# A graph attention layer on one core: the row epilogue of the block before is moved earlier in the block

### What does this kernel compute?

```python
h = relu(layernorm(x))
x_tan = logmap0(h)                        # arctanh(norm) * h / norm
e = leaky_relu(x_tan @ a[:128] + (x_tan @ a[128:]).T, 0.2)
attention = softmax(where(adj > 0, e, -9e15), axis=1)
y = attention @ x_tan
out = x + proj(expmap0(y))                # tanh(norm) * y / norm, norm cut at 0.999
```

### Which lines change?

Seven places in program order change; no operation is added or removed. GpSimd does the inverse root ahead of a block's third load instead of behind it, and issues the addition of x ahead of the fourth load instead of behind it. VectorE does the norm at slot 2 of quarter 2 (before: slot 4), and the gain at slots 4 and 5 of quarter 2 (before: slots 0 and 1 of quarter 3). ScalarE does the tanh at tile 39 (before: 45), and the four scaled sums at tiles 44 to 47 (before: 54 to 57). SyncE issues the store of the block before ahead of the first transpose of the next block instead of behind it.

```diff
-    SQUARES_AT, TANH_AT, SCALED_AT = 9, 45, 54
+    SQUARES_AT, TANH_AT, SCALED_AT = 9, 39, 44
...
                 transpose(b * NQ + 2)
                 transpose(b * NQ + 3)
+                if b > 0:
+                    store(b - 1)
                 if b + 1 < NB:
                     transpose(b * NQ + 4)
                 else:
                     sp.dma_start(xb[:, :, :], rows(x, b)).then_inc(xb_in, 16)
-                if b > 0:
-                    store(b - 1)
...
                 load(b * NQ + 6)
+                if b > 0:
+                    root(b)
                 load(b * NQ + 7)
                 if b > 0:
-                    root(b)
+                    add_x(b)
                 load(b * NQ + 8)
-                if b > 0:
-                    add_x(b)
...
-                if (k, slot) == (2, 4):
+                if (k, slot) == (2, 2):
                     fin_norm(b)
-                if (k, slot) in ((3, 0), (3, 1)):
-                    fin_gain(b, slot)
+                if (k, slot) in ((2, 4), (2, 5)):
+                    fin_gain(b, slot - 4)
```

### Where does the old version spend its time?

The page is one execution under the profiler, slowest core; times in us unless marked ns, Lnnn a source line. Parts: engine busy times, 40 slices in busy tenths (PEclk is TensorE's granted clock), DMA queues, the critical chain, the costliest instruction groups (busy, mean ns, idle before and its releaser), DMA issues.

```text
span 1247.2 us, 30657 instructions
## 1 busy us (share of the span) xinstructions
PE 1194.6 (96%) x11669; PEld 1172.8 (94%) x11669; DVE 1132.0 (91%) x1868; ACT 1136.8 (91%) x2012; POOL 301.3 (24%) x495
## 2 busy tenths in 40 slices
PE   7777999999999999999999999999999999999996
PEld 6667999999999999999999999999999999999996
DVE  8799999999999899999999899999999999999533
ACT  5896899999999899999999989999999999999995
POOL 3100013214141322314241422314231320413010
PEclk9987999999999999999999999999999999999998
DMA  9962879788979889898979889888989878896321
GB/s 231 186 141 52 152 153 168 142 167 156 181 137 173 156 152 174 152 174 156 164 140 181 162 144 165 156 175 150 166 158 169 162 143 172 153 170 127 52 44 26
DMA packets 198034, 186.55 MB, mean 150 GB/s; under 512 B 138432, under 2 KB 163072, under 8 KB 197888
## 3 DMA queue, kind: packets, MB, share of 16 engines
q0 software_dynamic: 44784, 138.17, 58.8%
q1 hardware_dynamic: 153104, 46.44, 21.1%
HBM read 281.02 MB, written 4.23 MB: 229 GB/s over the span
## 4 chain that ended last, share of the span: by engine, by line
PE 67%; issue 8%; ACT 8%; POOL 7%; DVE 5%; DMA 3%; SPq 0%; ACTq 0%; DVEq 0%; POOLq 0%
PE acc L959 56%; PE mb L944 11%; ACT mb L432 3%; ACT p_sb L445 2%; POOL s_sb L370 2%; POOL fs L381 2%; DMA s_sb<-in_adj_dram 1%; POOL fs L379 1%; POOL fs L382 1%; DMA mt<-sc 1%; DVE junk L644 1%; ACT ob L457 1%; POOL fs L380 1%; DVE sc L654 1%; DVE s_sb L546 1%
## 5 line engine op out<-in xcount | busy, mean ns | idle before, releaser
L959 PE MATMUL acc<-v,p_sb 128*128 128x129 f32 x8192 | 1027.4, 279 | 0.0
L959 PEld LDWEIGHTS acc<-v,p_sb 128*128 128x128 f32 x8192 | 956.5, 192 | 0.0
L644 DVE CUSTOM_DVE_ANT_0 junk<-s_sb,brow 128x2048 bf16<-128x2048 bf16 x248 | 565.5, 2280 | 0.0
L445 ACT ACTIVATE p_sb<-mb,pbias 128x512 f32<-128x512 f32 x640 | 430.1, 676 | 16.1 <-PE acc L959 11.8
L432 ACT ACTIVATE mb<-a8row,rbias 128x512 f32<-128x512 f32 x640 | 434.5, 679 | 0.0
L445 ACT ACTIVATE p_sb<-t_sb,bias 128x512 f32<-128x512 f32 x384 | 276.1, 719 | 63.0 <-DVE t_sb L717 41.5
L370 POOL DMA_DIRECT2D s_sb<-in_adj_dram x256 | 147.6, 600 | 673.0 <-PE mb L944 321.5
L944 PE MATMUL mb<-diag,s_sb 128*128 128x128 bf16 x3072 | 263.6, 220 | 19.2 <-DVE diag L701 9.1
L944 PEld LDWEIGHTS mb<-diag,s_sb 128*128 128x128 bf16 x3072 | 212.1, 98 | 36.8 <-ACT mb L432 19.6
L717 DVE SCALAR_TENSOR_TENSOR t_sb<-a8row,nb,mt 128x512 f32<-128x512 f32 x256 | 190.0, 744 | 1.2 <-ACT p_sb L445 1.2
L717 DVE SCALAR_TENSOR_TENSOR t_sb<-a8row,nb,mb 128x512 f32<-128x512 f32 x128 | 95.2, 744 | 61.1 <-PE mb L944 60.2
(11 more groups left out here) (121 smaller groups left out, 346.8 us busy)
## 6 DMA issues: line engine op xcount, KB each, us to landing
s_sb<-in_adj_dram POOLq DMA_DIRECT2D x256, 512.0 KB, 8.8
v<-in_x_dram SPq DMA_DIRECT2D x8, 512.0 KB, 7.2
a8row<-a_rows_dram SPq DMA_DIRECT2D x16, 256.0 KB, 3.8
ob<-in_x_dram POOLq DMA_DIRECT2D x15, 256.0 KB, 5.3
out_dram<-ob SPq DMA_DIRECT2D x15, 256.0 KB, 2.5
mt<-sc SPq DMA_TRANSPOSE x64, 4.7
xb<-in_x_dram SPq DMA_DIRECT2D x1, 256.0 KB, 3.7
out_dram<-ob SPq DMA_DIRECT2D x2, 128.0 KB, 1.8
```

The costliest lines, as they stand in the source:

```text
L445: nc.scalar.activation(p_sb[:, g % 4, :], source, ACT.Exp, bias=offset).then_inc(exp_ok, 1)
L644: V.tensor_tensor_reduce(product, mask_at(item // R, r), brow[:, k * QW:(k + 1) * QW], 1.0, -1.0, ALU.mult, ALU.max, pm[:, r, k:k + 1]).th ...
L959: last = T.matmul(acc[:, c:c + DV], p_sb[:, g % 4, r * P:(r + 1) * P], v[:, col_of(g), :], start=(j == 0 and r % 2 == 0), stop=True, skip_ ...
```

### What were the times without the change?

| | |
|---|---|
| time, median of 3 runs | 1250.17 us (1249.04 to 1251.34) |
| profiled execution, its own time | 1249.04 us |
| its span in the profile | 1247.2 us |
| TensorE busy (matmuls) | 1194.6 us, 96% |
| ScalarE busy | 1136.8 us, 91% |
| VectorE busy | 1132.0 us, 91% |
| GpSimd busy | 301.3 us, 24% |
| DMA of the 16 engines, software queue | 58.8% |

### What happened to the run time?

The edit cost 0.77% of the run time.

The changed kernel took 1261.51 us (median of 4 runs, 1260.65 to 1262.34), the kernel before 1250.76 us beside it (1249.04 to 1252.02). The ratio is 1.0077, with a 95% interval of 1.0059 to 1.0094: slower by 10.75 us, where 1244.0 us was forecast. The two medians differ by 0.86%, which lies inside that interval.

What follows compares the result with a forecast made beforehand. TensorE was taken as the floor, 69.9 us a block against 70.4 us measured. The early root's 0.43 us for each of 14 blocks, 6 us, with nothing from tail or setup, gave 1244.0 us, from 1239.0 to 1250.5.

Steps and rivals of the forecast that it cites:

- The size of the gain from the early root: VectorE's wait for GpSimd's root, 1.4 us a block, vanishes; 0.43 us for each of 14 blocks arrives, 6 us.
- The other moves cost the same busy time elsewhere: Gain, scaled sums and store, moved within the block, were said to cost the same busy time elsewhere.
- The early gain, tanh and scaled sums cost nothing: ScalarE may wait some tenths for the gain ahead of tile 44, which its lead was expected to absorb.
- The fourth load behind the addition costs nothing: Fourth load behind the addition of x, issued 1 to 2 us later with 256 KB more in its queue; not summed.
- the way to the other side: Late fourth load or gain wait costs some 0.4 us a block more than gained: 1256 us; slower had chance 0.10.
- The moved store: SyncE's store, counted among the other moves that cost the same busy time elsewhere; no size of its own.

### Why was the prediction wrong?

The prediction said 1244.0 us, 6 us faster; the kernel took 1261.51 us against 1250.76 us, 10.75 us slower. The main cause is the order of two transfers in GpSimd's queue: the addition of x (256 KB, accumulating) now goes ahead of a block's fourth load of `adj`, and the load's entries come too late for VectorE. With the addition's bytes cut to a quarter at the same place the kernel fell to 1.001 times the time before, from 1.0077: 8.4 us. In the sum that gave 1244.0 us this delay stood at nothing.

**The size of the gain from the early root: right.** The prediction took VectorE's wait of 1.4 us a block for GpSimd's inverse root, said that it would vanish, and that 0.43 us a block would reach TensorE, 6 us. With only root and norm moved the kernel took 1244.07 us against 1249.04 us, ratio 0.996 (0.9945 to 0.9974), and a block 70.22 us in place of 70.61, which is 0.39 us. The prediction also said that TensorE, at 69.9 us a block, would let only a part of the 1.4 us arrive. No run went below that pace, and VectorE's waits for TensorE's masks grew by 11.0 us. One smaller thing was off: the root was taken to last 9.8 us at its new place, and lasted 11.6 us in the changed kernel, which still left 2.5 us before the norm.

**"The other moves cost the same busy time elsewhere": wrong, twice.**

- *The early gain, tanh and scaled sums cost nothing, as ScalarE's lead absorbs a wait of some tenths for the gain: wrong, 5 us.* The wait itself was sized right, at 0.5 us a block; that it would be absorbed was not. The scaled sums now stand ahead of tile 44's exponential, while VectorE writes the gain behind its step for tile 45. With root, norm, gain, tanh and scaled sums early but both orders of transfers as before, the kernel took 1248.50 us beside 1249.57 us (ratio 1.000, 0.9991 to 1.001), so 0.4% or 5 us more than with root and norm alone. ScalarE waited for the gain in all 14 middle blocks, 7.2 us in all, and TensorE's waits for ScalarE's scores were 7.3 us in place of 2.2. Then the addition was also held back: counted from VectorE's seed of the block's inverse root, it was issued after 42.7 us in the mean, against 39.1 us before the change and 31.8 us without the hold. That won nothing (1.0005). So the addition's transfer is not the reason, and what is left are the moved steps of the engines. Whether the wait for the gain does it, or the four scaled sums of 0.39 us so close behind it, was not separated. These 5 us cancel the gain of the root.

- *The fourth load behind the addition costs nothing: wrong, 9.6 us.* The prediction named this mechanism as the way to the other side, with a chance of 0.10 for a slower kernel, and gave it 1 to 2 us of later issue and 256 KB more in the queue; in its sum it stood at nothing. The issue was not what counted. Measured from the seed of the inverse root (VectorE's step that lets GpSimd begin the root), the load went out 29.2 us later in the mean, and 29.3 us with both orders of transfers put back. The bytes ahead of it counted: its four transfers landed 7.6, 9.7, 11.9 and 14.1 us after their issue (means over 13 blocks), against 5.2, 7.5, 9.6 and 11.7 us with the orders put back, so 2.1 to 2.4 us later. The room was too small for that. VectorE needs the first two transfers together. In the kernel before, the second had landed 2.6 us before it was needed, and 1.4 us with the other steps early and the orders put back. In the changed kernel VectorE waited for these entries in 12 of 13 blocks, 10.8 us in all. With both orders of transfers put back its waits for entries were 0.6 us, and the time fell from 1.0077 to 1.000 of that before, 9.6 us.

**The moved store: no part in it that the time shows.** With the store alone back behind the transpose the ratio was 1.0072 (1.0052 to 1.0092). It becomes harmful together with a late addition: with the addition alone put behind the load and the store left ahead of the transpose the kernel took 1268.38 us, since the store waits for the addition to land (12.3 us after its issue, in place of 4.6) and SyncE's transposes wait behind the store.

The sum: root and norm -5.0 us, gain, tanh and scaled sums early +5.0 us, orders of transfers +9.6 us, together +9.6 us; measured +10.75 us by the medians and 9.6 us by the ratio. As each term is the difference between two kernels of one chain, the sum closes by itself; what it shows is the size of each step.

The Trainium skill ("DMA: Bandwidth & Descriptors", section "Two DMAs through the same engine are not ordered") states that within one queue of one DMA engine descriptors start in order but are pipelined. By that rule a load behind the addition starts behind the addition's descriptors, and an addition behind the load starts behind the load's. The traces agree with both: the load's first transfer landed after 7.6 us in the mean with the addition ahead and 5.2 us with it behind, while the addition itself then landed after 12.8 us in place of 4.6.

### What carries over to other kernels?

Before moving a small transfer earlier in an engine's program, look at what stands behind it in the same queue, and compare the room of that load with how much later its transfers will land, not with the issue cost of the small one: here the room was 2.6 us before the change and 1.4 us once the other steps stood early, and 256 KB put ahead made the load land 2.1 to 2.4 us later. Put the transfer whose result can wait behind the one with the deadline, and look at what waits for it in turn: here both orders put back were worth 9.6 us, and the addition's alone, with the store still early, made the kernel slower. And when an epilogue's steps move together, check at each consumer that its producer stands ahead of it in the other engine's order: here ScalarE, 91% busy, waited 0.5 us a block for the gain, and with the scaled sums close behind the kernel lost 5 us.

### What did the runs show that was not expected?

How much the 256 KB delay the load behind them depends on the block and on what else is in flight. The loads before moved 2 MB in 11.7 us, about 180 KB a us, at which 256 KB would be 1.5 us (an estimate from those two numbers). With the addition ahead and the store late the load's transfers landed 1.4 to 2.1 us later in the mean than with both orders put back, which is near that; with the store early too it was 2.1 to 2.4 us, and in the worst block 3.3 to 3.9 us more than in the same block before the change.

Of the 14 small operations of GpSimd's root in one block of the changed kernel eight take 0.20 us, three 0.6 to 1.3 us, and three 2.1 to 2.2 us, as these lines show:

```profile
563.94 2.12 POOL L381 TENSOR_TENSOR fs<-con,fs 128x4 f32<-128x4 f32 x1
566.14 0.20 POOL L382 TENSOR_TENSOR fs<-fs 128x4 f32<-128x4 f32 x1
```
```profile
563.73 2.28 DVE L644 CUSTOM_DVE_ANT_0 junk<-s_sb,brow 128x2048 bf16<-128x2048 bf16 x1
```

The three long ones end when a row maximum of VectorE with two SBUF inputs (2.28 us) ends: the one here began at 563.73 and ended at 566.01, the operation that began at 563.94 ended at 566.06. The Trainium skill ("GPSIMD Engine Reference", section "Key points") states that GpSimd shares its SBUF interfaces with VectorE and contends with VectorE instructions with two SBUF inputs; the trace agrees for these three. So a root of 14 small operations took 11.6 us, from 558.18 to 569.77, where 14 times 0.20 is 2.8 us.
